# Causal attention: the scores of sixteen heads issued together over four row groups, and half of the probability copies on another engine

**Trace summary.** How to read it: one execution, slowest core, us unless ns; L and a number is a source line. 1 busy time by engine, 2 the same in 40 slices (tenths; PEclk the granted TensorE clock), 3 DMA queues, 4 the chain that set the end, 5 groups by cost and what they waited for, 6 DMA issues and landing times.

```text
span 1091.5 us, 21391 instructions
## 1 busy us (share of the span) xinstructions
PE 1006.2 (92%) x7492; PEld 840.4 (77%) x7492; DVE 712.1 (65%) x1438; ACT 453.7 (42%) x1365; POOL 395.2 (36%) x446
## 2 busy tenths in 40 slices
PE   3999999999999999977878999987999999987997
PEld 3888888888888888866767888875777777765885
DVE  5577676767676767647996334342357777787984
ACT  2544343434343434344413443433334544443552
POOL 3165454545454545427734342530000000101331
PEclk9999999999999999997888999996579999998997
DMA  9210000000000000002020000000000000000000
GB/s 376 90 81 2 1 1 0 0 0 0 0 0 0 0 0 0 0 1 70 13 53 1 1 0 0 0 0 1 1 1 2 1 0 0 0 1 1 20 19 39
DMA packets 5384, 21.14 MB, mean 19 GB/s; under 512 B 1848, under 2 KB 2112, under 8 KB 4384
## 3 DMA queue, kind: packets, MB, share of 16 engines
q1 hardware_dynamic: 4224, 18.51, 4.5%
q0 software_dynamic: 544, 1.44, 0.5%
q10 hardware_dynamic: 576, 0.66, 0.2%
HBM read 18.51 MB, written 2.10 MB: 19 GB/s over the span
## 4 chain that ended last, share of the span: by engine, by line
PE 60%; issue 16%; DVE 12%; POOL 5%; ACT 4%; DMA 1%; ACTq 0%; POOLq 0%; DVEq 0%
PE ps L452 7%; PE ps L748 6%; PE ps L454 5%; PE ps L453 5%; PE ps L587 5%; POOL hT_lo L1767 4%; PE ps L522 4%; PE ps L539 3%; PE ps L761 3%; PE ps L568 2%; PE ps L776 2%; DVE arena L1258 2%; PE ps L553 2%; PE ps L826 1%; PE ps L742 1%
## 5 line engine op out<-in xcount | busy, mean ns | idle before, releaser
L1686 POOL TENSOR_TENSOR arena<-arena 96x256 f32<-96x256 f32 x256 | 208.9, 835 | 214.7 <-DVE arena L1258 214.6
L943 ACT ACTIVATE arena<-ps,arena 128x128 f32<-128x128 f32 x256 | 90.4, 365 | 198.6 <-DVE arena L1268 190.8
L1257 DVE TENSOR_TENSOR arena<-ps,rope_c 96x512 f32<-96x512 f32 x128 | 87.8, 686 | 128.3 <-PE ps L454 128.2
L452 PE MATMUL ps<-xn_lo,wc_hi 128*96 (+1 forms) x512 | 154.1, 301 | 1.0 <-ACTq L316 0.9
L919 ACT ACTIVATE arena<-ps 128x256 f32<-128x256 f32 (+2 forms) x260 | 110.0, 479 | 106.1 <-PE ps L553 44.7
L454 PE MATMUL ps<-xn_hi,wc_hi 128*96 (+1 forms) x512 | 143.4, 280 | 0.0
L453 PE MATMUL ps<-xn_hi,wc_lo 128*96 (+1 forms) x512 | 143.0, 279 | 0.0
L1767 POOL TENSOR_TENSOR hT_lo<-arena,hT_hi 128x512 fp32r<-128x512 f32 x64 | 83.7, 1330 | 111.4 <-ACT hT_hi L1054 111.3
L1112 ACT ACTIVATE late<-ps,arena 128x128 f32<-128x128 f32 x256 | 73.0, 368 | 103.9 <-DVE arena L1484 103.9
L452 PEld LDWEIGHTS ps<-xn_lo,wc_hi 128*96 128x96 f32 x512 | 82.3, 161 | 29.0 <-issue 18.5
L1384 DVE SCALAR_TENSOR_TENSOR x<-ps,arena,x 128x256 f32 (+1 forms) x128 | 53.1, 477 | 73.1 <-PE ps L454 73.0
(11 more groups left out here) (206 smaller groups left out, 2244.1 us busy)
## 6 DMA issues: line engine op xcount, KB each, us to landing
arena<-in_L_ffn_fc_w SPq DMA_DIRECT2D x2, 2048.0 KB, 9.9
x<-in_x SPq DMA_DIRECT2D x2, 1024.0 KB, 7.5
arena<-in_L_xattn_Wq SPq DMA_DIRECT2D x2, 1024.0 KB, 12.5
arena<-in_L_xattn_Wo SPq DMA_DIRECT2D x1, 2048.0 KB, 22.9
out_x<-x SPq DMA_DIRECT2D x4, 512.0 KB, 2.6
arena<-in_L_xattn_w_kc_q SPq DMA_DIRECT2D x2, 768.0 KB, 14.0
arena<-in_L_xattn_W_qr SPq DMA_DIRECT2D x1, 768.0 KB, 17.0
arena<-in_L_ffn_w_down SPq DMA_DIRECT2D x1, 704.0 KB, 4.0
```

The costliest lines, as they stand in the source:

```text
L452: mm(o, w_hi, m_lo, start=start, stop=False)
L943: last = nc.scalar.activation(prob[:, p % 4, k, :], bank(SB + k // 2)[:, (k % 2) * P:(k % 2 + 1) * P], ACT.Exp, bias=nmax[:, p % 2, k:k + ...
L1257: V.tensor_tensor(t1[:, h, :], q, rc, ALU.mult)
L1686: last = G.tensor_tensor(roped[:, p % 2, h, lo:lo + GT], t1[:, h, lo:lo + GT], t2[:, h, other:other + GT], ALU.add)
```

**Starting point.**

| what | value |
| --- | --- |
| time, median of three | 1093.84 us |
| span of the profiled execution | 1091.5 us |
| PE busy | 1006.2 us (92%) |
| DVE busy | 712.1 us (65%) |
| ACT busy | 453.7 us (42%) |
| first to last start of the scores (L748) | 761.7 to 975.0 us |

**Computes.**

```python
qh = (q @ Wq.T).reshape(b, sq, NH, HD).transpose(0, 2, 1, 3)      # q = layernorm(x)
k, v = jnp.split(latent_kv @ Wkv_expand.T, 2, axis=-1)            # then split into heads
scores = jnp.einsum('bhqd,bhkd->bhqk', qh, kh) * inv_sqrt_d
scores = jnp.where(causal, scores, jnp.finfo(scores.dtype).min)
attn = jax.nn.softmax(scores, axis=-1)
out = jnp.einsum('bhqk,bhkd->bhqd', attn, vh)
x = x + out.transpose(0, 2, 1, 3).reshape(b, sq, H) @ Wout.T
```

**Change tried.** The scores of all four steps of a sequence are issued in the first of them. All four banks get the mask, then the 16 score matmuls follow with the row group `w` as the inner loop, each group into its own bank. The wait in front of this asks for all exponentials of the sequence before (`f`, a multiple of four), where each step asked only for those of four steps before. And the copies of the odd steps' transposed probabilities go from VectorE to ScalarE, after the exponentials of the same pipeline step.

```diff
             def scores3(g, i):
                 s = stage(g, i, S3, STEPS3, NG3)
-                if s is None:
+                if s is None or s[1] % 4:
                     return
...
-                wait(pe, s3_exp, f - 3)
-                mm(bank(w), identb[:], mask[:].rearrange("p k l -> p (k l)"), start=True, stop=False)
-                r = slice(32 * w, 32 * w + 32)
+                wait(pe, s3_exp, f)
                 t = slice(b * P, (b + 1) * P)
-                for ct in range(DC):
-                    for e in range(2):
-                        o = 2 * ct + e
+                for w in range(4):
+                    mm(bank(w), identb[:], mask[:].rearrange("p k l -> p (k l)"), start=True, stop=False)
+                for o in range(4):
+                    ct, e = o // 2, o % 2
+                    for w in range(4):
+                        r = slice(32 * w, 32 * w + 32)
                         last = mm(bank(w)[:, o * P:(o + 1) * P], q3[r, k // 8, e, ct, t], k3[r, k // 8, ct, t],
                                   start=False, stop=(o == 3))
-                last.then_inc(s3_mm, 1)
+                        if o == 3:
+                            last.then_inc(s3_mm, 1)
...
+            def probs_out3(g, i):                 # ScalarE
+                s = stage(g, i, T3, STEPS3, NG3)
+                if s is None or s[1] % 2 == 0:
+                    return
+                f = STEPS3 * s[0] + s[1]
+                act.wait_ge(t3_mm, f + 1)
+                wait(act, o3_mm, f - 1)
+                copy(probT3[:, 1].rearrange("p o t -> p (o t)"), bank(4)).then_inc(t3_out, 1)
...
             def probs_out3(g, i):                 # VectorE
                 s = stage(g, i, T3, STEPS3, NG3)
-                if s is None:
-                    return
+                if s is None or s[1] % 2:
+                    return
...
-                V.tensor_copy(probT3[:, k % 2].rearrange("p o t -> p (o t)"), bank(4)).then_inc(t3_out, 1)
+                V.tensor_copy(probT3[:, 0].rearrange("p o t -> p (o t)"), bank(4)).then_inc(t3_out, 1)
```

More of the change, by code:

```diff
@@ L734, in scores3 @@
                 s = stage(g, i, S3, STEPS3, NG3)
-                if s is None:
+                if s is None or s[1] % 4:
                     return
                 grp, k = s
-                f, half, b, w = STEPS3 * grp + k, 2 * grp + k // 8, k // 4 % 2, k % 4
+                f, half, b = STEPS3 * grp + k, 2 * grp + k // 8, k // 4 % 2
                 if k % 8 == 0:
                     pe.wait_ge(pj_out, 3 * half + 3)
-                wait(pe, s3_exp, f - 3)
-                mm(bank(w), identb[:], mask[:].rearrange("p k l -> p (k l)"), start=True, stop=False)
-                r = slice(32 * w, 32 * w + 32)
+                wait(pe, s3_exp, f)
                 t = slice(b * P, (b + 1) * P)
-                for ct in range(DC):
-                    for e in range(2):
-                        o = 2 * ct + e
+                for w in range(4):
[4 more added lines that the diff above has]
+                        r = slice(32 * w, 32 * w + 32)
                         last = mm(bank(w)[:, o * P:(o + 1) * P], q3[r, k // 8, e, ct, t], k3[r, k // 8, ct, t],
                                   start=False, stop=(o == 3))
-                last.then_inc(s3_mm, 1)
+                        if o == 3:
+                            last.then_inc(s3_mm, 1)
             def transpose3(g, i):
@@ L1146, in body3 @@
                 exps3(g, i)
+                probs_out3(g, i)
                 mixed_out(g, i)
@@ L1488, in probs_out3 @@
                 s = stage(g, i, T3, STEPS3, NG3)
-                if s is None:
+                if s is None or s[1] % 2:
                     return
-                grp, k = s
-                f = STEPS3 * grp + k
+                f = STEPS3 * s[0] + s[1]
                 dve.wait_ge(t3_mm, f + 1)
                 wait(dve, o3_mm, f - 1)
-                V.tensor_copy(probT3[:, k % 2].rearrange("p o t -> p (o t)"), bank(4)).then_inc(t3_out, 1)
+                V.tensor_copy(probT3[:, 0].rearrange("p o t -> p (o t)"), bank(4)).then_inc(t3_out, 1)
             def normalise3(g, i):
```

**Outcome.** New time over old: 1.0059, so slower.

With the change the kernel takes 1098.84 us (median of 16 runs, 1095.2 to 1102.06), against 1092.99 us before (16 runs, 1086.76 to 1095.11). The ratio is 1.0059, with a 95% interval of 1.0044 to 1.0075: a small loss.

What follows compares the result with a forecast made beforehand. TensorE was taken to set the pace at 12.7 us a sequence. A loop of 12.2 us plus 2 to 3 us of stalls gives about 15, 2.3 more; 16 sequences add about 37 us: 1132 us, between 1095 and 1172.

Steps and rivals of the forecast that it cites:

- The ring: Loop closed by the new wait, from scores through VectorE's row maxima to the last exponentials: 12.2 us without any stall.
- the half clock: TensorE's gaps may bring back the 0.50 clock and lengthen the scores; no size given.
- the scores of four row groups overlap: On TensorE, all 32 score instructions take about 1.7 us instead of 4 x 1.15 us, freeing 2.9 us a sequence.
- about 15 us a sequence: Time per sequence after the change: 12.2 us without stalls plus 2 to 3 us of VectorE's waiting.
- VectorE's own work between the first and the last row maximum: Nearly all VectorE's other work of a sequence stands there in its order: about 7.6 of 8.4 us.
- VectorE's stalls in the ring: VectorE waits for TensorE's transposes behind the scores and for copies queued on ScalarE: 2 to 3 us.
- the scores at 1.7 us: On TensorE, all 32 score instructions of a sequence, issued together with four row groups overlapping, take about 1.7 us.
- the handovers at 0.7: Passing work between engines, counted once per sequence in the loop: about 0.7 us.
- all 16 sequences alike: Each of the 16 sequences was taken to lose 2.3 us, about 37 us together.
- The 2.3 us: Extra time per sequence, about 15 us after the change against 12.7 us before.
- the sentence on the other side: Strongest counter-case: stalls vanish and early, half-clock sequences gain from shorter scores, giving about 1080 us; 0.11 for faster by over 0.2%.
- The sign: Whole kernel becomes slower: chance 0.84, against 0.11 faster by over 0.2% and 0.05 within 0.2%.

**Why the prediction was right in direction and wrong in size.**

**The main cause.** The change frees TensorE and takes the pace away from it, but the new wait hands the pace to a ring. There is one set of four PSUM banks for the scores. So the next sequence's scores wait for the last exponentials of this one, and its first row maximum waits for those scores. Between the first and the fourth row maximum stands most of VectorE's in-order work of a sequence. The ring was 13.0 us long at the full clock, where a sequence bound by TensorE took 12.7 us before. With nothing altered but VectorE's order, the four row maxima first, the changed kernel took 1065.66 us, ratio 0.9785 to before, instead of 1098.84. The gain of the change lay in that order.

**What makes it a loss and not a draw.** Two prices come with the ring, the copies on ScalarE and the half clock. With all copies left on VectorE the changed kernel took 1090.06 us (ratio 1.0016, no difference from before); the copies moved to ScalarE without the new order of scores took 1103.79 us (ratio 1.0134). The copy stands behind 1.14 us of exponentials in ScalarE's list, and TensorE's transposes wait for it. And with TensorE's gaps filled by unread matmuls the kernel took 1092.64 us (ratio 1.0007), its mean granted clock in the steady stretch back from 0.91 to 1.00. Either one undone is enough to bring the time back to that of before, and neither gives more; the order of the row maxima does. The two are not independent: the wait for the copy is also one of TensorE's gaps (2.3 to 2.4 us in the change, 1.25 to 1.28 us with all copies on VectorE), and with all copies on VectorE the mean clock of the same stretch rose too, to 0.95. Both undone at once was not tried.

**Right: slower, and by a ring.** The prediction said that the wait for all exponentials closes a ring through VectorE's list which is about as long as a sequence takes now even without a stall, and that VectorE would also wait inside it for transposes and for copies queued on ScalarE. The chain of waits shows these members. The forecast that the scores of four row groups overlap held too: 32 instructions in 1.10 us of the chain, against 1.08 us for 8 in one row group before. The Trainium skill says in "TensorEngine Tiling (Array Packing)", Key Properties, that different tiles can run their weight loads and matmuls in parallel. The trace agrees: four times the instructions took the time of one row group.

**Wrong: about 15 us a sequence.** The ring was summed to 14.2 to 15.2 us, and one at the full clock measured 13.0. VectorE's own work between the first and the last row maximum was counted well, 7.6 us against 7.71 busy. The failed terms are those that no row of the kernel before showed: VectorE's stalls in the ring were put at 2 to 3 us and took 1.84, and the scores at 1.7 us and the handovers at 0.7 took 1.10 and about 0.2 (3.46 us without VectorE's part, less 1.04 for the masks, 1.10 for the scores and 1.14 for the last exponentials). What matters is the small difference of two large sums: 13.0 less 12.7 us, not 15 less 12.7. With the half clock coming and going the eight middle sequences took 13.6 us each.

**Wrong: all 16 sequences alike.** The 2.3 us were multiplied by 16 to give 37 us (from 1093.84 that is 1131 us; 1132 was written). The first four sequences, which ran half clocked and bound by TensorE before (clock 0.69 in that stretch), gained 9.2 us; this stood only in the sentence on the other side. The eight in the middle lost 7.3 us. The last four lost 11.1 us, of which the prediction said nothing. Before the change they grew shorter, from 11.0 to 7.0 us, as TensorE has no projections left to issue there. After it they took 14.9, 16.3, 11.6 and 7.0 us, at a clock of 0.64 where it had been 0.92. That a ring which does not run through the projections does not shrink with them is argued, not shown by itself. But with the four row maxima first these four sequences took 36.1 us (adds at 928.18 and 964.29 us), 2.6 less than before, at a clock of 0.91: the order of VectorE's list undoes this loss as well.

**Half right: the clock.** The prediction named a return of the half clock as a risk without a size. It came: TensorE's gaps grew to 2.2 to 2.4 us, and behind some of them the granted clock fell to 0.50 (1.2 GHz) for a few microseconds. Behind the 2.41 us gap that ends at 881.64 us it was 0.50 from 883 to 885 us; behind the 2.23 us gap that ends at 873.38 us it stayed at 1.00. With the gaps filled by unread matmuls the kernel took 6.2 us less, the price of the half clock net of the filler's own work. The Trainium skill says in "TensorE: Matmul & The Clock Gate", Part 1, that the throttled state is the default and activity releases it. The run with the filled gaps agrees: with more matmuls the mean clock of the steady stretch was 1.00 instead of 0.91. How the 11.1 us of the last four sequences divide between the ring and the clock was not tried by itself; with the filler, whose last unread matmuls end at 959 us and so leave the last three sequences as they were, they took 44.0 us, 5.3 more than before.

**The sign was in part luck.** With the gaps filled the ring gave a draw, and so it did with the copies back on VectorE. That it came out as a loss hung on the half clock and the copies together, and to the half clock the prediction gave no size. That 16 times the measured 0.3 us (13.0 less 12.7) comes near the 5.9 us lost is chance too: the loss is made up of 9.2 us gained and 7.3 and 11.1 us lost.

**What to carry to other kernels.**

When work on the pacing engine is batched, look for the wait that the batch needs, and add up the loop which that wait closes, in each engine's order of issue; if the loop is as long as a round takes now (here 13.0 us against 12.7), the batch gains nothing. Then put the short producers that the loop waits for (here four row maxima of 0.69 us) at the head of their engine's list: that alone was worth 33 us here. A copy moved to an engine with more idle time is paid for when it lands behind a long instruction there and someone waits for it.

The Trainium skill advises in "TensorEngine Tiling (Array Packing)", PSUM Bottleneck, to use both ScalarE and VectorE for moving data out of PSUM after such a speedup. In this kernel the measurement decides against it as long as the order of the lists stays: 1098.84 us with both, 1090.06 us with VectorE alone. With the row maxima first only the split over both was run (1065.66 us), so there it stays open.

**What the runs showed of the hardware.**

Four row groups of 32 rows, each into a bank of its own, overlapped in full: 32 score instructions in 1.10 us of the chain, against 1.08 us for 8 in one row group. And the kernel became faster by giving TensorE more to do: with matmuls that nobody reads in its gaps, the mean granted clock of a 135 us stretch rose from 0.91 to 1.00 and the kernel fell from 1098.84 to 1092.64 us.
